# Expert stage: the second product as three single-pass products with W2 stationary, weights split by VectorE

## The chip, the cores and the metric

One core of one Trainium2 chip runs the whole program. The metric is the device time of one execution in microseconds (us), lower is better.

## The reference

Two pre-norm layers over 16 sequences of 256 tokens and 128 channels, all in f32: linear attention, a mixture of experts, a second attention of another kind, a gated mix. The change touches only the mixture of experts, whose core is:

```
perm = xf[rev]                                   # 8192 rows, sorted by expert, (8, 1024, 128)
h  = gelu(einsum('ecd,edf->ecf', chunks, W1))    # 8 experts, 128 -> 512
eo = einsum('ecf,efd->ecd', h, W2)               # 512 -> 128
out = zeros.at[rev].add(eo * sw[:, None])        # weighed, added back to the tokens
```

## The kernel before

The program has three stages. The first (to about 105 us) does the first attention, the routing and the list `SIDX` of sorted rows. The second, the **expert stage**, goes over the 8192 sorted rows in NG = 16 steps t of G = 4 tiles of 128 rows; each expert has two steps. The third does the second attention and the gated mix. Every engine runs its own hand-written list. `run_steps(count, stages)` calls, at each step s, the stages in the order of the list, each with t = s - lag; this order is the order of the instructions on the engine, and semaphores (`F[...]`) join the engines.

In the expert stage a step t is worked on like this:

- POOL `gather_rows(t)`: four indirect DMAs bring 4 x 128 rows into `xg` (two buffers); they may start when the turned rows of t - 2 are in PSUM.
- PE `turn_rows(t)` (L1058): four transposes, `xg` to bank 0 or 1 (`xgT_ps`).
- ACT `split_x(t)` (L546) copies the bank to `xhi` in type float32r; DVE `rest_x(t)` (L855) subtracts: `xlo` = bank - `xhi`.
- PE `hidden(t)` (L1067): for each of the four blocks f of 128 hidden channels three products with 512 moving columns, W1hi by xhi, W1hi by xlo, W1lo by xhi, into bank 2 + f (`h_ps`). It waits for `xlo(t)`, for `wlo`, and for the gelu of block f of t - 1.
- ACT `gelu(t)` (L553): four gelus of 128 x 512 into `h` (two buffers).
- PE `expert_rows(t)` (L1080): the second product, with a 128 x 128 piece of `h` stationary and `W2s` moving: 16 products of plain f32 with 128 columns, which the profile records as 32 matmuls; rows come out in bank 6 or 7 (`out_ps`).
- DVE `keep_rows(t)` (L863) copies the bank to `eo`; SP `store_experts(t)` writes it to DRAM. The third stage gathers from there, after all stores.

The weights of an expert (`W1s`, `W2s`, two buffers each) are loaded by SP; ACT `split_weights` (L538) makes W1hi, DVE `rest_weights` (L848) W1lo, both in the even steps. The lists are, on PE `(hidden, 1), (turn_rows, 0), (expert_rows, 2)`; on ACT `(split_weights, 0), (split_x, 0), (gelu, 1)`; on DVE `(rest_weights, 0), (rest_x, 0), (keep_rows, 2)`; on SP `(load_weights, 0), (store_experts, 4)`.

## Time and profile before

| what | us |
|---|---|
| median of 3 runs (404.2 to 409.39) | 407.82 |
| the profiled execution, its time | 407.34 |
| its span, first to last instruction | 405.6 |
| mean granted TensorE clock, share of full | 0.924 |

The span is 1.7 us shorter than the time of its own execution; the rest lies outside the instructions. In the profile L12 is line 12 of the kernel; PE is the matmul side of TensorE, PEld its weight loads, DVE is VectorE, ACT ScalarE, POOL GpSimd, SP SyncE. A duration is that of one instruction from start to end; neighbours on an engine overlap, so the distance from start to start (the pitch below) is shorter than the duration.

### The profile page before, as it was taken

The numbers are of one execution on the slowest core, as the hardware profiler recorded it, in microseconds if no ns is written. First come the engines' busy times: TensorE is split into PE (matmuls) and PEld (weight loads), VectorE is DVE, ScalarE is ACT, GpSimd is POOL, SyncE is SP. The second block draws the span as 40 slices with busy tenths as digits, with TensorE's granted clock in tenths as the row PEclk, the third lists the DMA queues.
The fourth block names the chain that finished last, engine by engine and source line by source line (L and its number), as shares of the span: only waits on it lengthen the run. The fifth ranks groups of instructions, "written<-read, shape, count | busy, mean of one in ns | idle before, by whom it ended". The sixth has DMA issues, their size and how long they took to land.

```text
span 405.6 us, 7622 instructions
## 1 busy us (share of the span) xinstructions
PE 343.5 (85%) x2436; PEld 311.6 (77%) x2436; DVE 246.0 (61%) x618; ACT 232.7 (57%) x725; POOL 232.9 (57%) x379
## 2 busy tenths in 40 slices
PE   3799999736479999999999236899999999999972
PEld 2689999515259999999999225799999998999961
DVE  2499998789212313231322017999999989999900
ACT  3479998550024425342535044688888888887750
POOL 6256763530576656565600287788888888874231
PEclk9999999955569999999999758999999999999988
DMA  4112111130011441443240111011111111110011
GB/s 146 35 29 76 57 53 40 40 116 2 26 53 52 144 126 56 142 145 117 68 144 26 65 45 34 27 35 34 33 48 40 40 40 44 53 44 21 15 40 39
DMA packets 15943, 24.23 MB, mean 60 GB/s; under 512 B 3488, under 2 KB 9632, under 8 KB 15904
## 3 DMA queue, kind: packets, MB, share of 16 engines
q1 hardware_dynamic: 11808, 15.35, 11.2%
q0 software_dynamic: 4096, 8.40, 8.0%
q8 instruction: 20, 0.33, 0.3%
q14 instruction: 19, 0.16, 0.1%
HBM read 15.34 MB, written 8.39 MB: 59 GB/s over the span
## 4 chain that ended last, share of the span: by engine, by line
PE 71%; POOL 9%; DVE 7%; issue 7%; ACT 2%; DMA 1%; POOLq 0%; DVEq 0%; ACTq 0%; SPq 0%
PE psum L1130 15%; PE psum L1087 14%; PE psum L1076 4%; PE psum L1078 4%; PE psum L1077 4%; PE psum L1112 3%; PE psum L966 3%; PE psum L999 2%; POOL e L405 2%; PE psum L1123 2%; PE psum L1189 2%; POOL rstd L353 2%; PE psum L1064 2%; PE psum L1149 2%; PE psum L1204 2%
## 5 line engine op out<-in xcount | busy, mean ns | idle before, releaser
L391 POOL DMA_INDIRECT xg<-xn_dram,SIDX x64 | 61.7, 964 | 56.8 <-PE psum L1064 21.4
L405 POOL DMA_INDIRECT e<-eo_dram,EIDX x64 | 62.6, 978 | 42.6 <-DMA eo_dram<-eo 25.6
L1130 PE MATMUL psum<-ident,p 128*128 128x128 f32 x512 | 64.9, 275 | 0.0
L1130 PEld LDWEIGHTS psum<-ident,p 128*128 128x128 f32 x512 | 58.5, 142 | 1.9 <-DVE p L900 0.2
L1087 PE MATMUL psum<-W2s,h 128*128 128x128 f32 x512 | 59.6, 275 | 0.0
L1087 PEld LDWEIGHTS psum<-W2s,h 128*128 128x128 f32 x512 | 58.4, 192 | 0.1
L934 DVE TENSOR_TENSOR p<-qn,psum 128x1024 f32<-128x1024 f32 x32 | 37.6, 1217 | 4.9 <-PE psum L1149 4.8
L551 ACT ACTIVATE xhi<-psum 128x512 fp32r<-128x512 f32 x16 | 9.4, 590 | 53.2 <-PE psum L1064 53.2
L900 DVE TENSOR_TENSOR p<-qke,psum 128x1024 f32<-128x1024 f32 x32 | 38.1, 1215 | 2.6 <-ACT qke L620 2.6
L558 ACT ACTIVATE h<-psum 128x512 f32<-128x512 f32 x64 | 33.3, 608 | 2.0 <-PE psum L1078 1.7
L860 DVE TENSOR_TENSOR xlo<-psum,xhi 128x512 fp32r<-128x512 f32 x16 | 11.0, 688 | 36.6 <-ACT xhi L551 36.6
L868 DVE COPY eo<-psum 128x512 f32<-128x512 f32 x16 | 11.1, 691 | 33.5 <-PE psum L1087 33.5
L586 ACT ACTIVATE e<-e,GW 128x128 f32<-128x128 f32 x64 | 22.1, 395 | 15.3 <-DMA e<-eo_dram,EIDX 15.0
L1076 PE MATMUL psum<-xhi,W1hi 128*128 128x512 f32 x64 | 27.6, 431 | 2.8 <-DVE xlo L860 2.8
L1078 PE MATMUL psum<-xhi,W1lo 128*128 128x512 f32 x64 | 26.1, 408 | 0.0
L1077 PE MATMUL psum<-xlo,W1hi 128*128 128x512 f32 x64 | 25.9, 405 | 0.0
L570 ACT ACTIVATE scratch<-X,nmean 128x128 f32<-128x128 f32 x64 | 25.0, 393 | 0.7
L346 POOL TENSOR_SCALAR veps<-mv 128x2 f32<-128x2 f32 x32 | 7.2, 224 | 30.8 <-DVE mv L696 29.7
L353 POOL TENSOR_TENSOR rstd<-veps,neg_half 128x2 f32<-128x2 f32 x32 | 22.5, 702 | 0.0
L544 ACT ACTIVATE W1hi<-W1s 128x512 fp32r<-128x512 f32 x8 | 5.1, 634 | 28.2 <-DMA W2s<-w 28.2
L852 DVE TENSOR_TENSOR W1lo<-W1s,W1hi 128x512 fp32r<-128x512 f32 x8 | 5.6, 694 | 23.7 <-ACT W1hi L544 23.7
L437 POOL TENSOR_TENSOR rstd<-veps,neg_half 128x2 f32<-128x2 f32 x16 | 11.2, 700 | 15.2 <-ACT veps L579 15.2
(172 smaller groups left out, 887.9 us busy)
## 6 DMA issues: line engine op xcount, KB each, us to landing
eo_dram<-eo SPq DMA_DIRECT2D x16, 256.0 KB, 3.6
X<-x SPq DMA_DIRECT2D x16, 128.0 KB, 2.4
xn_dram<-xm SPq DMA_DIRECT2D x16, 128.0 KB, 1.7
W1s<-w SPq DMA_DIRECT2D x8, 256.0 KB, 2.9
W2s<-w SPq DMA_DIRECT2D x8, 256.0 KB, 3.3
out<-fin SPq DMA_DIRECT2D x16, 128.0 KB, 1.8
xg<-xn_dram,SIDX POOLq DMA_INDIRECT x64, 2.6
e<-eo_dram,EIDX POOLq DMA_INDIRECT x64, 2.6
```

What stands on the lines that cost most here:

```text
L353: pool.tensor_tensor(nb["rstd"][i][:], nb["veps"][i][:], neg_half[:], ALU.pow)\
L391: pool.indirect_dma_start(xg[i][:, j, :], None, xn_dram, bass.IndirectOffsetOnAxis(ap=SIDX[:, t * G + j:t * G + j + 1], axis=0))\
L405: pool.indirect_dma_start(e[t % 4][:, n, c, :], None, eo_dram, bass.IndirectOffsetOnAxis(ap=EIDX[:, j:j + 1], axis=0))\
L558: act.activation(h[t % 2][:, f, :], bank[2 + f], ACT.Gelu).then_inc(F["h"], 1)
L570: act.activation(scratch[i][:, n, :], X[:, t * TPB + n, :], ACT.Square, bias=nb["nmean"][i][:, n:n + 1], accum_out=square_sums[i][:, n:n + ...
L900: dve.tensor_tensor(*outer_kv(i, n), ALU.mult).then_inc(C["p1" if n else "p1_0"], 1)
L934: dve.tensor_tensor(p2[n][:].rearrange("p (d h e) -> p d h e", h=HEADS, d=HD), qn[i][:, n, :].rearrange("p (h d) -> p d h", d=HD).unsqueeze(3)
L1076: pe.matmul(bank[2 + f], hi, xhi[i][:], start=True, stop=False)
L1077: pe.matmul(bank[2 + f], hi, xlo[i][:], start=False, stop=False)
L1078: pe.matmul(bank[2 + f], lo, xhi[i][:], start=False, stop=True).then_inc(F["h_ps"], 1)
L1087: ins = pe.matmul(bank[6 + i][:, n * D:(n + 1) * D], h[i][:, f, n * P:(n + 1) * P], W2s[half][:, f * D:(f + 1) * D], start=(f == 0), stop= ...
L1130: ins = pe.matmul(dst, part, ident[:], start=(j == 0), stop=(j == len(parts) - 1), is_transpose=True)
```

## The change

The second product takes the form of the first. ACT copies every gelu output to `hhi` (float32r) right behind the gelu, after waiting for it; DVE subtracts `hlo` = `h` - `hhi`. `W2s` is split too, into `W2hi` and `W2lo`, and both weight splits are now whole on DVE. PE `expert_columns(t)` does for each f three products with 512 moving columns into bank 6, with W2 stationary, so channels come out on the partitions; DVE `keep_columns` copies them to `oT`; PE `turn_back(t)` turns them with four transposes into bank 7, a whole step later; DVE `keep_rows` copies that to `eo` as before. `h` has one buffer for each f instead of two for all; SP waits for the splits of the weights, not for the product that used them.

```
--- before.py
+++ after.py
@@ -131,7 +131,10 @@
         W2s = two("W2s", [P, FB * D])
         W1hi, W1lo = two("W1hi", [P, FF], F32R), two("W1lo", [P, FF], F32R)
         xhi, xlo = two("xhi", [P, G * P], F32R), two("xlo", [P, G * P], F32R)
-        h = two("h", [P, FB, G * P])
+        W2hi, W2lo = two("W2hi", [P, FB * D], F32R), two("W2lo", [P, FB * D], F32R)
+        h = [sb(f"h{i}", [P, G * P]) for i in range(FB)]
+        hhi, hlo = two("hhi", [P, FB, G * P], F32R), two("hlo", [P, FB, G * P], F32R)
+        oT = two("oT", [P, G * P])
         xg = two("xg", [P, G, D])
         eo = two("eo", [P, G, D])
 
@@ -234,7 +237,7 @@
         centred_ps = sem("centred_ps")
         centred_w = sem("centred_w")
         w_in = [sem(f"w_in{i}") for i in range(2)]
-        F = {n: sem("f_" + n) for n in """xgT_ps xhi xlo whi wlo h_ps h out_ps eo""".split()}
+        F = {n: sem("f_" + n) for n in """xgT_ps xhi xlo whi w2hi wlo w2lo h_ps h hhi hlo outT_ps oT out_ps eo""".split()}
         xg_in = [sem(f"xg_in{i}") for i in range(2 * G)]
         eo_stored = [sem(f"eo_stored{i}") for i in range(2)]
         e_in = [sem(f"e_in{i}") for i in range(4 * TPB)]
@@ -280,7 +283,8 @@
                 if t % 2 == 0:
                     half = t // 2 % 2
                     if t >= 4:
-                        sp.wait_ge(F["out_ps"], t - 2)
+                        sp.wait_ge(F["wlo"], t // 2 - 1)
+                        sp.wait_ge(F["w2lo"], t // 2 - 1)
                     sp.dma_start(W1s[half][:], w1[(t // 2)]).then_inc(w_in[half], 16)
                     sp.dma_start(W2s[half][:].rearrange("p (f d) -> p f d", f=FB), w2[(t // 2)])\
                         .then_inc(w_in[half], 16)
@@ -535,14 +539,6 @@
             act.wait_ge(centred_ps, 1)
             act.activation(WC[:, 0:3 * D], bank[3][:, 0:3 * D], ACT.Copy).then_inc(centred_w, 1)
 
-            def split_weights(t):
-                if t % 2 == 0:
-                    half = t // 2 % 2
-                    act.wait_ge(w_in[half], 32 * (t // 4 + 1))
-                    if t >= 4:
-                        act.wait_ge(F["h_ps"], FB * (t - 2))
-                    act.activation(W1hi[half][:], W1s[half][:], ACT.Copy).then_inc(F["whi"], 1)
-
             def split_x(t):
                 i = t % 2
                 act.wait_ge(F["xgT_ps"], t + 1)
@@ -550,15 +546,26 @@
                     act.wait_ge(F["h_ps"], FB * t - FB)
                 act.activation(xhi[i][:], bank[i], ACT.Copy).then_inc(F["xhi"], 1)
 
-            def gelu(t):
-                for f in range(FB):
+            def activate(t, blocks):
+                i = t % 2
+                if t >= 2:
+                    act.wait_ge(F["outT_ps"], t - 1)
+                for f in blocks:
                     act.wait_ge(F["h_ps"], FB * t + f + 1)
-                    if f == 0 and t >= 2:
-                        act.wait_ge(F["out_ps"], t - 1)
-                    act.activation(h[t % 2][:, f, :], bank[2 + f], ACT.Gelu).then_inc(F["h"], 1)
+                    if t >= 1:
+                        act.wait_ge(F["hlo"], FB * t - FB + f + 1)
+                    act.activation(h[f][:], bank[2 + f], ACT.Gelu).then_inc(F["h"], 1)
+                    act.wait_ge(F["h"], FB * t + f + 1)
+                    act.activation(hhi[i][:, f, :], h[f][:], ACT.Copy).then_inc(F["hhi"], 1)
+
+            def activate_first(t):
+                activate(t, (0, 1, 2))
+
+            def activate_last(t):
+                activate(t, (3,))
 
             run_steps(NG, [
-                (split_weights, 0), (split_x, 0), (gelu, 1)])
+                (activate_first, 1), (split_x, 0), (activate_last, 1)])
 
             act.wait_ge(F["h"], FB * NG)
             act.activation(spare_c[:], GW[:, 0, 0:1], ACT.Exp)
@@ -845,12 +852,21 @@
             chain(dve.tensor_scalar(GS[:], GE[:], 1.0, None, ALU.add))
             chain(dve.reciprocal(GW[:, 0, :], GS[:]))
             chain(dve.tensor_tensor(GW[:, 1, :], GE[:], GW[:, 0, :], ALU.mult))
-            def rest_weights(t):
+            def split_weights(t):
                 if t % 2 == 0:
                     half = t // 2 % 2
-                    dve.wait_ge(F["whi"], (t // 2) + 1)
+                    dve.wait_ge(w_in[half], 32 * (t // 4 + 1))
+                    if t >= 4:
+                        dve.wait_ge(F["h_ps"], FB * (t - 2))
+                        dve.wait_ge(F["outT_ps"], t - 2)
+                    dve.tensor_copy(W1hi[half][:], W1s[half][:]).then_inc(F["whi"], 1)
+                    dve.tensor_copy(W2hi[half][:], W2s[half][:]).then_inc(F["w2hi"], 1)
+                    dve.wait_ge(F["whi"], t // 2 + 1)
                     dve.tensor_tensor(W1lo[half][:], W1s[half][:], W1hi[half][:].bitcast(F32), ALU.subtract)\
                         .then_inc(F["wlo"], 1)
+                    dve.wait_ge(F["w2hi"], t // 2 + 1)
+                    dve.tensor_tensor(W2lo[half][:], W2s[half][:], W2hi[half][:].bitcast(F32), ALU.subtract)\
+                        .then_inc(F["w2lo"], 1)
 
             def rest_x(t):
                 i = t % 2
@@ -860,15 +876,39 @@
                 dve.tensor_tensor(xlo[i][:], bank[i], xhi[i][:].bitcast(F32), ALU.subtract)\
                     .then_inc(F["xlo"], 1)
 
+            def rest_hidden(t, blocks):
+                i = t % 2
+                for f in blocks:
+                    dve.wait_ge(F["hhi"], FB * t + f + 1)
+                    dve.tensor_tensor(hlo[i][:, f, :], h[f][:], hhi[i][:, f, :].bitcast(F32), ALU.subtract)\
+                        .then_inc(F["hlo"], 1)
+
+            def rest_hidden01(t):
+                rest_hidden(t, (0, 1))
+
+            def rest_hidden2(t):
+                rest_hidden(t, (2,))
+
+            def rest_hidden3(t):
+                rest_hidden(t, (3,))
+
+            def keep_columns(t):
+                i = t % 2
+                dve.wait_ge(F["outT_ps"], t + 1)
+                if t >= 2:
+                    dve.wait_ge(F["out_ps"], t - 1)
+                dve.tensor_copy(oT[i][:], bank[6]).then_inc(F["oT"], 1)
+
             def keep_rows(t):
                 i = t % 2
                 dve.wait_ge(F["out_ps"], t + 1)
                 if t >= 2:
                     dve.wait_ge(eo_stored[i], 16 * (t // 2))
-                dve.tensor_copy(eo[i][:], bank[6 + i].rearrange("p (n d) -> p n d", n=G)).then_inc(F["eo"], 1)
+                dve.tensor_copy(eo[i][:], bank[7].rearrange("p (n d) -> p n d", n=G)).then_inc(F["eo"], 1)
 
             run_steps(NG, [
-                (rest_weights, 0), (rest_x, 0), (keep_rows, 2)])
+                (split_weights, 0), (rest_hidden01, 1), (keep_rows, 3), (rest_hidden2, 1), (rest_x, 0),
+                (rest_hidden3, 1), (keep_columns, 2)])
 
             def maxima(t):
                 i = t % 2
@@ -1077,19 +1117,31 @@
                     pe.matmul(bank[2 + f], hi, xlo[i][:], start=False, stop=False)
                     pe.matmul(bank[2 + f], lo, xhi[i][:], start=False, stop=True).then_inc(F["h_ps"], 1)
 
-            def expert_rows(t):
+            def expert_columns(t):
                 i, half = t % 2, t // 2 % 2
-                pe.wait_ge(F["h"], FB * t + FB)
-                if t >= 2:
-                    pe.wait_ge(F["eo"], t - 1)
+                if t % 2 == 0:
+                    pe.wait_ge(F["w2lo"], t // 2 + 1)
+                if t >= 1:
+                    pe.wait_ge(F["oT"], t)
+                for f in range(FB):
+                    hi, lo = (w[half][:, f * D:(f + 1) * D] for w in (W2hi, W2lo))
+                    pe.wait_ge(F["hlo"], FB * t + f + 1)
+                    pe.matmul(bank[6], hi, hhi[i][:, f, :], start=(f == 0), stop=False)
+                    pe.matmul(bank[6], hi, hlo[i][:, f, :], start=False, stop=False)
+                    ins = pe.matmul(bank[6], lo, hhi[i][:, f, :], start=False, stop=(f == FB - 1))
+                ins.then_inc(F["outT_ps"], 1)
+
+            def turn_back(t):
+                i = t % 2
+                pe.wait_ge(F["oT"], t + 1)
+                if t >= 1:
+                    pe.wait_ge(F["eo"], t)
                 for n in range(G):
-                    for f in range(FB):
-                        ins = pe.matmul(bank[6 + i][:, n * D:(n + 1) * D], h[i][:, f, n * P:(n + 1) * P],
-                                        W2s[half][:, f * D:(f + 1) * D], start=(f == 0), stop=(f == FB - 1))
+                    ins = pe.transpose(bank[7][:, n * D:(n + 1) * D], oT[i][:, n * P:(n + 1) * P], ident[:])
                 ins.then_inc(F["out_ps"], 1)
 
             run_steps(NG, [
-                (hidden, 1), (turn_rows, 0), (expert_rows, 2)])
+                (hidden, 1), (turn_back, 3), (turn_rows, 0), (expert_columns, 2)])
 
             pe.wait_ge(C["heads"], 6)
             pe.wait_ge(F["eo"], NG)
```

## Rows read from the trace of the kernel before

**Rows 1.** The page, part 1: busy time (share of the span) and instructions.
```profile
PE 343.5 (85%) x2436; PEld 311.6 (77%) x2436; DVE 246.0 (61%) x618; ACT 232.7 (57%) x725; POOL 232.9 (57%) x379
```

**Rows 2.** Busy time by stretch: us, engines' busy time, granted clock, DMA, GB/s.
```profile
161.00:188.00 27.00, 27.00 (x194) 24.77 (x192) 6.73 (x10) 11.24 (x22) 15.61 (x17) 1.00 0.38 117
```

**Rows 3.** Chain that ended last, 161 to 176 us: start, us, piece.
```profile
164.84 3.57 PE psum L1087 x32
```

**Rows 4.** Timeline of PE: start us, duration us, instruction.
```profile
161.38 0.48 PE L1076 MATMUL psum<-xhi,W1hi 128*128 128x512 f32 x1
161.70 0.40 PE L1077 MATMUL psum<-xlo,W1hi 128*128 128x512 f32 x1
161.93 0.40 PE L1078 MATMUL psum<-xhi,W1lo 128*128 128x512 f32 x1
...
164.24 0.60 PE L1064 MATMUL psum<-ident,xg 128*128 128x128 f32 x4
164.67 3.74 PE L1087 MATMUL psum<-W2s,h 128*128 128x128 f32 x32
168.17 0.47 PE L1076 MATMUL psum<-xhi,W1hi 128*128 128x512 f32 x1
...
174.93 0.48 PE L1076 MATMUL psum<-xhi,W1hi 128*128 128x512 f32 x1
```

**Rows 5.** Waits, 120 to 218 us: total, times, longest.
```profile
ACT xhi L551 <- PE psum L1064: 25.4, 8, 4.2
...
POOL xg L391 <- PE psum L1064: 21.4, 11, 2.1
```

**Rows 6.** Timeline of ACT, expert stage and third stage.
```profile
165.42 0.63 ACT L544 ACTIVATE W1hi<-W1s 128x512 fp32r<-128x512 f32 x1 [4.78 <-DMA W2s<-w]
165.96 0.58 ACT L551 ACTIVATE xhi<-psum 128x512 fp32r<-128x512 f32 x1
166.43 2.05 ACT L558 ACTIVATE h<-psum 128x512 f32<-128x512 f32 x4
...
304.84 0.18 ACT L570 ACTIVATION_READ_ACCUMULATOR scratch<-X,nmean 128x1 f32 x1
305.06 0.20 ACT L579 ACTIVATE veps<-square_sum 128x2 f32<-128x2 f32 x1
```

**Rows 7.** Groups of DVE instructions: busy us, mean ns; then a pair in the timeline.
```profile
L747 DVE TENSOR_SCALAR em<-eq 128x512 f32<-128x512 f32 x16 | 6.4, 400 | 2.1 <-ACT eq L495 2.1
...
L852 DVE TENSOR_TENSOR W1lo<-W1s,W1hi 128x512 fp32r<-128x512 f32 x8 | 5.6, 694 | 23.7 <-ACT W1hi L544 23.7
...
166.08 0.69 DVE L852 TENSOR_TENSOR W1lo<-W1s,W1hi 128x512 fp32r<-128x512 f32 x1 [3.73 <-ACT W1hi L544]
166.69 0.68 DVE L860 TENSOR_TENSOR xlo<-psum,xhi 128x512 fp32r<-128x512 f32 x1
```

**Rows 8.** Timeline, POOL and DVE; last, line 391 in sum (min/median/max ns).
```profile
104.71 1.21 POOL L391 DMA_INDIRECT xg<-xn_dram,SIDX  x1 [19.63 <-DVE SIDX L836]
...
105.57 0.69 DVE L852 TENSOR_TENSOR W1lo<-W1s,W1hi 128x512 fp32r<-128x512 f32 x1
...
165.11 0.94 POOL L391 DMA_INDIRECT xg<-xn_dram,SIDX  x1 [2.09 <-PE psum L1064]
166.36 1.23 POOL L391 DMA_INDIRECT xg<-xn_dram,SIDX  x1 [0.30 <-issue]
...
L391 POOL DMA_INDIRECT xg<-xn_dram,SIDX x64: 938/944/1258, 104.7 to 202.7; - x64
```

**Rows 9.** Timeline at both ends of the expert stage.
```profile
127.52 0.48 PE L1076 MATMUL psum<-xhi,W1hi 128*128 128x512 f32 x1
...
215.57 0.48 PE L1076 MATMUL psum<-xhi,W1hi 128*128 128x512 f32 x1
...
216.55 2.67 ACT L558 ACTIVATE h<-psum 128x512 f32<-128x512 f32 x4 [1.72 <-PE psum L1078]
...
225.77 0.69 DVE L868 COPY eo<-psum 128x512 f32<-128x512 f32 x1 [2.88 <-PE psum L1087]
```

## The prediction, made before the changed kernel was run

> **What bounds the kernel now.** The page's busy shares come first: PE has 85% of the span, no other engine over 61% [rows 1]. An average can hide a stage with another limit, so the expert stage is read by itself: in a stretch of 27 us (161 to 188) PE is busy in all 27 of them at the full granted clock (1.00, the 2.4 GHz level), DVE in 6.73, ACT in 11.24 and POOL in 15.6 [rows 2]. The chain that ended last passes through nothing but PE there; per step the largest piece is the second product with 3.57 us [rows 3]. The waits tell the same from the other side: ACT waits for PE's results, POOL waits for PE to free a buffer [rows 5]. So the stage is bound by PE, and its length is the number of steps times PE's time in one.
>
> That time from the timeline of PE [rows 4]: `hidden` from 161.38 to 164.24, 2.86 us; its first product takes 0.32 to the next start (it follows plain f32 work), the others 0.23 each. `turn_rows` 0.43 (164.24 to 164.67), `expert_rows` 3.50 (164.67 to 168.17). Two steps take 174.93 - 161.38 = 13.55 us, 6.78 each; over the stage, from the hidden product of t = 2 to that of t = 15, it is (215.57 - 127.52) / 13 = 6.77 [rows 9].
>
> **The change on PE.** Removed: 3.50 us a step. Added: 12 products of the kind of `hidden` (same shapes and types) and four transposes of the kind of `turn_rows`. The order becomes `hidden`, `turn_back`, `turn_rows`, `expert_columns`. The 0.09 for the first product behind f32 work is now paid by `expert_columns`, and `hidden` follows it without: 12 x 0.23 = 2.76. Sum: 2.76 + 0.43 + 0.43 + 2.86 = 6.48 us, 0.29 less than 6.77. The new second product alone is 0.64 cheaper than the old, `hidden` 0.10; the turning back takes 0.43 of that again.
>
> **The change on ACT.** It loses the W1hi copy and gets four SBUF copies a step, each behind its own gelu. Pitches: 0.54 for an SBUF source, 0.47 for PSUM [rows 6]. A wait of ACT for its own last result costs 0.04 beyond the end (304.84 + 0.18 to 305.06) [rows 6]. Four gelus take 2.05, three pitches of 0.48 and one duration of 0.60; the copy is taken as the W1hi copy, 0.63 long. So a block is gelu 0.60 + 0.04, copy, and the next gelu 0.54 after the copy's start: 1.18 us. Count from g0, the first gelu's start; it lies 0.98 behind `hidden`'s start H (215.57 to 216.55) [rows 9]. The second stands at g0 + 1.18, the third at 2.36, `split_x` at 3.54, the last gelu at 4.02, its copy at 4.66 and done, with 0.03 for the signal, at 5.32. ACT needs 5.2 of 6.48 us: not the bound. `hidden` waits for the last gelu's bank until g0 + 4.63, long before it comes to that bank.
>
> **The change on DVE.** Per step seven instructions of 128 x 512, in even steps four more. A difference of this size lasts 0.69 and has a pitch of 0.61 (166.08 to 166.69) [rows 7]. The order is now: split of the weights (even s), `hlo` 0 and 1 of s - 1, `keep_rows(s - 3)`, `hlo` 2, `rest_x(s)`, `hlo` 3, `keep_columns(s - 2)`. PE's next `hidden` waits for `rest_x`; before, it stood first, now work is queued ahead of it, and all of that counts. Odd step, from g0: `hlo` 0 at 1.30, `hlo` 1 at 2.48, `keep_rows` 3.09, `hlo` 2 3.70, `rest_x` 4.31, its result for PE 0.74 later at 5.05, that is H + 6.03. PE comes back at H + 6.48: hidden, 0.45 spare. Then `hlo` 3 at 5.32 (its copy's end), `keep_columns` at 5.93, DVE free at 6.54, 0.06 behind the next g0.
>
> Even step: two copies and two differences come first. The trace has no f32 to float32r copy on DVE from SBUF to SBUF. Bounds: the SBUF `TENSOR_SCALAR` of 128 x 512 f32, 0.40 us [rows 7], and the difference, 0.69. I take 0.40 (one source, all in SBUF: the same form). With a pitch of 0.32, the split is 2 x 0.32 + 2 x 0.61 = 1.86; the copy of W2 between the copy and the difference of W1 fills the wait for its own result. `hlo` 0 starts at 0.06 + 1.86 = 1.92, `rest_x` at 1.92 + 4 x 0.61 = 4.36, ready for PE at H + 6.08: still hidden, 0.40 spare. With the slow copy it is 2.44 for the split and H + 6.66: 0.18 late in each of 6 even steps from t = 4 on, 1.1 us. That goes into the range. By the Trainium skill, VectorE: DVE Perf Modes, section The perf-mode tier table, a copy of f32 in SBUF runs at two elements a cycle and a `tensor_tensor` of f32 at one; the two rows agree in kind, and by it too the copy would be the fast one.
>
> **Moved waits.** SP loads the weights of the next expert when the last are split, earlier than before; nothing waits for that. `turn_back` waits for `oT` of the step before: ready some 1.2 us into the step, wanted at 2.76. `expert_columns` wants `hlo` made a step earlier. The gathers wait for `turn_rows(t - 2)`, which now comes every 6.48 us; four gathers take 4 x 1.25 = 5.0.
>
> **The ends.** The start, bound by the first gathers and by `xlo(1)`, stays. The `hidden` of t = 2 comes 0.64 earlier (2.86 for 3.50), at 126.88; that of t = 15 at 126.88 + 13 x 6.48 = 211.12, 4.45 earlier. The drain is longer. Before, `eo` of t = 15 ends at 226.46, H + 10.89 [rows 9]. Now: last `hhi` H + 0.98 + 3 x 1.18 + 1.30 = H + 5.82 (no `split_x` in between), `hlo` 3 0.61, `keep_columns(14)` 0.74: H + 7.17; `turn_back(14)` 0.43, which stands ahead of `expert_columns(15)`; that 2.86 and 0.20 to the result: H + 10.66; `keep_columns` 0.74, `turn_back` 0.67, `keep_rows` 0.69: H + 12.76 = 223.88. Against 226.46 it is 2.6 us earlier. What follows is the same work: span 405.6 - 2.6 = 403.0, that execution's time 407.34 - 2.6 = 404.7. The median of the runs is 0.5 above it: 407.82 - 2.6 = 405.2.
>
> **Rivals.**
>
> *A, the copies of the split are held up by POOL* (the other side). Against it: the first L852 started inside a gather (105.57, the gather from 104.71 for 1.21) and lasted its usual 0.69; but a copy in the fast form never stood beside a gather. For it: the two do get in each other's way, since a gather that starts inside L852 takes 1.23 instead of 0.94 [rows 7, 8], at most 1.26. If each copy waits for one whole gather, 2 x 0.94 is added to the split; 0.40 of it is hidden, 1.48 is late in 6 even steps: 8.9 us, time 405.2 + 8.9 = 414.1. From 0.83 us of blocking per expert on it is slower than before (0.40 + 2.6 / 6). Chance 0.15. The Trainium skill, SBUF — State Buffer, section Who interferes with whom, has the rule that speaks against this change: a copy in the two-port mode, or an instruction with two SBUF inputs, shares ports with GpSimd, and whoever comes second waits for the whole instruction. The longer gather agrees with it in one direction; no row here shows the other.
>
> *B, POOL held up by DVE.* Now four `hlo` a step and the splits have two SBUF inputs or are such copies. At 0.29 more for each gather POOL needs 4 x 1.54 = 6.2 a step, just inside 6.48. If one gather for each expert also meets the whole split (1.86), the pair takes 8 x 1.25 + 1.86 + 7 x 0.29 = 13.9 against 12.96, 0.9 x 6.5 = 6 us: 411. Chance 0.10, as a gather has a step in hand.
>
> *C, DVE and ACT without overlap.* If waits make every piece cost its duration (DVE 0.72, ACT block 1.31), the even step has `rest_x` ready at H + 7.7, 1.2 late, 7.4 us: 412.6. Against it: the pitches of neighbours in rows 6 and 7. Chance 0.10.
>
> *D, PE faster than the sum.* If products in one bank came at 0.21 instead of 0.23, 24 x 0.02 = 0.5 a step, 6 us: 399. Chance 0.05; nothing shows it.
>
> **How the numbers follow.** The forecast, PE-bound at 6.48 a step, has 0.60 and gives 405.2; its own range with the slow copy and the spread of the runs is 402 to 408. Reaching into A, B and C in part, the range for 8 in 10 is 401 to 411. A change of 2% is 8.2 us, about what a measurement of this kernel can tell from none. Faster by more needs D on top of luck: 0.04. Slower by more (over 416) needs A worse than its price, or A with B: 0.07. The rest, 0.89, is within 2%.
>
> **What would show it.** Right: the matmul starts of `hidden` 12.96 us apart for each expert, PE without idle time before `hidden`, DVE busy about 5 to 6 us a step. A: the weight copies over 0.5 us. B: PE waiting for gathers before `turn_rows`. C: PE waiting for `xlo` in even steps, copies of normal length. Wrong altogether would be a PE step above 6.6 with no idle time in it, so that the price of a product was misread.

## The result and the profile after the change

The changed kernel took **402.4 us** (median of 22 runs, 401.3 to 405.8) against 407.0 us for the kernel before (22 runs, 404.0 to 409.4). The ratio is 0.989, 95% interval 0.987 to 0.991: the medians are 4.6 us apart, a small move (under 2%), but clear of the noise. The forecast was 2.6 us less. So the sign and the bound held, the size did not. Single runs of one kernel lie up to 5 us apart, so where a time below comes from one run, the argument goes by the steps in its profile.

The profiled execution has a span of 399.9 us, 5.7 less than before (405.6). Not all of that is the change. The rows that split it (start us, duration us, engine, line, instruction) come from the timelines of both kernels; first the changed one:

```profile
103.35 1.22 POOL L395 DMA_INDIRECT xg<-xn_dram,SIDX  x1 [19.62 <-DVE SIDX L843]
...
125.62 0.40 PE L1116 MATMUL psum<-xhi,W1hi 128*128 128x512 f32 x1
...
208.17 0.39 PE L1116 MATMUL psum<-xhi,W1hi 128*128 128x512 f32 x1
...
220.09 0.69 DVE L907 COPY eo<-psum 128x512 f32<-128x512 f32 x1 [0.75 <-PE psum L1140]
...
223.59 0.94 POOL L409 DMA_INDIRECT e<-eo_dram,EIDX  x1 [25.38 <-DMA eo_dram<-eo]
```

and the one row of before that the rows shown ahead don't have, the first gather of the third stage:

```profile
229.26 0.94 POOL L405 DMA_INDIRECT e<-eo_dram,EIDX  x1 [25.61 <-DMA eo_dram<-eo]
```

| stretch | before | after | difference |
|---|---|---|---|
| start to the first gather of rows | 104.71 | 103.35 | -1.36 |
| first gather to `hidden` of t = 2 | 22.81 | 22.27 | -0.54 |
| `hidden` of t = 2 to that of t = 15 | 88.05 | 82.55 | -5.50 |
| `hidden` of t = 15 to the third stage's first gather | 13.69 | 15.42 | +1.73 |
| that gather to the end | 176.3 | 176.3 | 0 |

The 1.36 at the start is not the change's: that code is the same, and the run of the same changed kernel in experiment 5 has the first gather at 104.93; over the profiles of all experiments it lies anywhere from 102.9 to 105.6. The expert stage, from first gather to first gather, is 124.55 before and 120.24 after: **-4.3 us**, close to the difference of the medians. A step of the steady part is 88.05 / 13 = 6.77 before and 82.55 / 13 = 6.35 after; 6.48 was forecast.

In what follows H is the start of a step's `hidden`, a segment is the time from the start of one piece of work on PE to the start of the next, and a pair is two steps, that is one expert.

The stage is still bound by PE. Its busy times in a stretch of 27 us (columns as in [rows 2]: stretch, PE, PEld, DVE, ACT, POOL, granted clock, DMA share, GB/s):

```profile
154.00:181.00 27.00, 27.00 (x141) 22.78 (x140) 22.72 (x38) 21.89 (x40) 16.68 (x17) 1.00 0.42 128
```

PE is busy in all 27 at the full granted clock as in [rows 2], but DVE went from 6.73 to 22.72 and ACT from 11.24 to 21.89. By the page, over the whole program, PE lost 8.6 us of busy time and DVE gained 60 [rows 1]:

```profile
PE 334.9 (84%) x2180; PEld 295.3 (74%) x2180; DVE 306.0 (77%) x722; ACT 268.9 (67%) x781; POOL 235.3 (59%) x379
```

The waits from 120 to 212 us (who waits for whom: total, times, longest):

```profile
DVE hlo L883 <- ACT hhi L559: 15.3, 26, 1.1
POOL xg L395 <- PE psum L1104: 15.1, 11, 1.5
PE psum L1116 <- DVE xlo L876: 1.4, 1, 1.4
```

POOL still waits 15.1 us for PE [rows 5], so the gathers are ahead of it. PE waits once for DVE, at t = 1, in the start of the stage.

One even step in the timeline: PE at the start of each segment, DVE where it splits the weights and `x`, and a gather beside it:

```profile
157.62 1.12 POOL L395 DMA_INDIRECT xg<-xn_dram,SIDX  x1 [0.30 <-issue]
...
158.45 0.55 DVE L862 CAST W1hi<-W1s 128x512 fp32r<-128x512 f32 x1
158.92 0.41 DVE L863 CAST W2hi<-W2s 128x512 fp32r<-128x512 f32 x1
...
162.86 0.68 DVE L876 TENSOR_TENSOR xlo<-psum,xhi 128x512 fp32r<-128x512 f32 x1
163.76 0.39 PE L1116 MATMUL psum<-xhi,W1hi 128*128 128x512 f32 x1
...
166.51 0.60 PE L1140 MATMUL psum<-ident,oT 128*128 128x128 f32 x4
166.95 0.60 PE L1104 MATMUL psum<-ident,xg 128*128 128x128 f32 x4
167.30 0.48 PE L1129 MATMUL psum<-hhi,W2hi 128*128 128x512 f32 x1
...
170.12 0.39 PE L1116 MATMUL psum<-xhi,W1hi 128*128 128x512 f32 x1
```

`hidden` 2.75 (163.76 to 166.51), `turn_back` 0.44, `turn_rows` 0.35, `expert_columns` 2.82. And `xlo` is complete at 163.54, barely 0.2 ahead of PE's product at 163.76 where 0.40 was forecast. This lead of DVE's result over PE is called the cover below: by so much DVE may become slower before PE waits.

### The profile page after: what moved, and what is told of

The parts are those of the page before. It is cut to its first block, busy times and chain, and to the rows that moved or that the text cites. A ratio compares the mean times of both kernels' runs of the same rounds, so it can differ in the third digit from the quotient of the medians.

```text
span 399.9 us, 7353 instructions
## 1 busy us (share of the span) xinstructions
PE 334.9 (84%) x2180; PEld 295.3 (74%) x2180; DVE 306.0 (77%) x722; ACT 268.9 (67%) x781; POOL 235.3 (59%) x379
## 4 chain that ended last, share of the span: by engine, by line
PE 69%; POOL 9%; DVE 8%; issue 7%; ACT 3%; DMA 2%; POOLq 0%; DVEq 0%; ACTq 0%; SPq 0%
PE psum L1182 15%; PE psum L1116 4%; PE psum L1118 4%; PE psum L1117 4%; PE psum L1131 3%; PE psum L1129 3%; PE psum L1130 3%; PE psum L1164 3%; PE psum L1006 3%; POOL e L409 2%; PE psum L1175 2%; PE psum L1039 2%; PE psum L1241 2%; POOL rstd L357 2%; PE psum L1201 2%
## 5 line engine op out<-in xcount | busy, mean ns | idle before, releaser
L395 POOL DMA_INDIRECT xg<-xn_dram,SIDX x64 | 64.0, 999 | 50.5 <-DVE SIDX L843 19.6
L883 DVE TENSOR_TENSOR hlo<-h,hhi 128x512 fp32r<-128x512 f32 x64 | 43.5, 688 | 20.3 <-ACT hhi L559 19.9
L557 ACT ACTIVATE h<-psum 128x512 f32<-128x512 f32 x64 | 37.7, 589 | 18.8 <-PE psum L1118 18.0
L559 ACT ACTIVATE hhi<-h 128x512 fp32r<-128x512 f32 x64 | 40.5, 633 | 2.0
L1116 PE MATMUL psum<-xhi,W1hi 128*128 128x512 f32 x64 | 26.2, 409 | 2.8 <-DVE xlo L876 2.8
L1129 PE MATMUL psum<-hhi,W2hi 128*128 128x512 f32 x64 | 26.3, 411 | 0.0
L1131 PE MATMUL psum<-hhi,W2lo 128*128 128x512 f32 x64 | 25.0, 391 | 0.0
L1130 PE MATMUL psum<-hlo,W2hi 128*128 128x512 f32 x64 | 25.0, 391 | 0.0
L547 ACT ACTIVATE xhi<-psum 128x512 fp32r<-128x512 f32 x16 | 9.3, 583 | 22.1 <-PE psum L1104 22.0
L627 ACT ACTIVATE qke<-qk,rstd 128x256 f32<-128x256 f32 x32 | 16.0, 506 | 5.4 <-POOL rstd L433 4.3
```

What stands on the lines that cost most here:

```text
L395: pool.indirect_dma_start(xg[i][:, j, :], None, xn_dram, bass.IndirectOffsetOnAxis(ap=SIDX[:, t * G + j:t * G + j + 1], axis=0))\
L557: act.activation(h[f][:], bank[2 + f], ACT.Gelu).then_inc(F["h"], 1)
L559: act.activation(hhi[i][:, f, :], h[f][:], ACT.Copy).then_inc(F["hhi"], 1)
L883: dve.tensor_tensor(hlo[i][:, f, :], h[f][:], hhi[i][:, f, :].bitcast(F32), ALU.subtract)\
L1116: pe.matmul(bank[2 + f], hi, xhi[i][:], start=True, stop=False)
L1129: pe.matmul(bank[6], hi, hhi[i][:, f, :], start=(f == 0), stop=False)
```

## The experiments

The theory: the stage is PE's own time in a step, the gain is that time's fall, and the DVE and ACT chain lies just behind it. Every diff is against the changed kernel. Experiments 1 to 4 and 6 to 8 were timed once each, the others six times.

**1 and 2. What lies right behind PE?** Both leave the turning back out (`eo` then holds columns where rows belong), and banks 6 and 7 take turns. The second also gives the copies of the weights back to ACT.

```diff
             run_steps(NG, [
-                (hidden, 1), (turn_back, 3), (turn_rows, 0), (expert_columns, 2)])
+                (hidden, 1), (turn_rows, 0), (expert_columns, 2)])
```

> Leaves out turning the columns back (rows of eo are then columns of the product); VectorE keeps all its instructions, keep_rows copies the same bank a second time, banks 6 and 7 alternate. Measured in the changed kernel: two steps of hidden are 12.70 us apart. Theory 1, PE is the only bound and has room behind it: four transposes less, 0.44 a step, two steps take 11.8. Theory 2, DVE and ACT stand right behind PE: the xlo of the even step is ready 6.19 us after the last hidden's start, PE comes at 6.35; with a shorter PE step DVE falls behind from step to step pair, as the split of the weights no longer starts with the new hidden but 1.5 us later. Then the odd step takes 5.9, the even step 6.6 to 6.7: a pair of 12.5 to 12.6, and the idle time of PE stands before hidden, released by xlo.

Measured: time 400.1, steps of 6.06 and 6.61 in turn, 12.67 a pair (from the starts of the `hidden` products). The waits from 127 to 205 us:

```profile
PEld psum L1114 <- DVE xlo L876: 6.3, 12, 0.8
PE psum L1114 <- DVE xlo L876: 2.4, 6, 0.4
```

PE's segments would add up to 5.9. It stands idle for `xlo`, more so in steps that split weights. Taking 0.43 a step off PE thus brings 0.03 in a settled pair (12.70 to 12.67) and 0.6 from `hidden` of t = 2 to that of t = 15: DVE and ACT are the next bound, at once. The time is shorter by more because the drain is: from `hidden` of t = 15 to the third stage 12.71 in place of 15.42, with no turning back in it.

> As e1_no_turn, and the two copies of the weights (W1hi, W2hi) go to ACT at the head of its even step, where it waits over 1.1 us for the first block anyway. Theory 2 (DVE's split is what holds e1): DVE is relieved of 0.8 us in each even step, xlo comes at 5.86, PE is the bound again with 5.92: a pair of 11.9 to 12.0. Theory 1 expects no difference from e1, both at 11.8. If e1 stays long for another reason (the ACT chain), this run stays where e1 is, at 12.5 or above.

```diff
+                    act.activation(W1hi[half][:], W1s[half][:], ACT.Copy).then_inc(F["whi"], 1)
+                    act.activation(W2hi[half][:], W2s[half][:], ACT.Copy).then_inc(F["w2hi"], 1)
...
-                    dve.tensor_copy(W1hi[half][:], W1s[half][:]).then_inc(F["whi"], 1)
-                    dve.tensor_copy(W2hi[half][:], W2s[half][:]).then_inc(F["w2hi"], 1)
```

Measured: time 396.4, steps 6.06 and 6.10, 12.17 a pair. The timeline of one step, from `hidden` to the next:

```profile
163.36 0.50 PE L1122 MATMUL psum<-xhi,W1hi 128*128 128x512 f32 x1
...
168.66 0.68 DVE L884 TENSOR_TENSOR xlo<-psum,xhi 128x512 fp32r<-128x512 f32 x1
169.41 0.48 PE L1122 MATMUL psum<-xhi,W1hi 128*128 128x512 f32 x1
```

`xlo` ends at 169.34, 5.98 behind `hidden`, and PE starts 0.07 later. With the wait bare this is the chain of the prediction: first gelu at H + 1.04 (0.98 forecast), second `hlo` 2.45 later (2.48), `rest_x` 1.81 behind it (1.83), its result to PE 0.75 (0.74). That is 6.05 where 6.03 was forecast. So the pair is not the 11.9 to 12.0 of the expectation, in which PE was the bound again. From `hidden` of t = 2 to t = 15 it is 79.10, 3.4 less than in the changed kernel; another 2.7 of the shorter time is the drain, as in experiment 1.

**3. Which step has how much cover?** One more DVE instruction with two SBUF inputs (pitch 0.61) for each expert.

```diff
                     dve.wait_ge(w_in[half], 32 * (t // 4 + 1))
+                    dve.tensor_tensor(ballast[:], W1s[half][:], W2s[half][:], ALU.add)
```

> The changed kernel with one more VectorE instruction of 128 x 512 (pitch 0.61) ahead of each split of the weights, its result unused. Theory of the prediction, corrected by the trace after: the even step has 0.16 us of cover (xlo ready at 6.19, PE at 6.35), so 0.45 of the 0.61 shows: a pair of 13.15 instead of 12.70, some 2.7 us in all. If the cover were the 0.40 of the prediction, a pair of 12.9. Rival, PE alone binds with room behind it: no change at 12.70.

Measured: steps 6.47 and 6.72, 13.19 a pair, time 406.1. The end of an even step in the timeline:

```profile
171.84 0.39 PE L1118 MATMUL psum<-xhi,W1hi 128*128 128x512 f32 x1
...
177.82 0.68 DVE L878 TENSOR_TENSOR xlo<-psum,xhi 128x512 fp32r<-128x512 f32 x1
178.56 0.50 PE L1118 MATMUL psum<-xhi,W1hi 128*128 128x512 f32 x1 [0.23 <-DVE xlo L878]
```

Of 0.61 us, 13.19 - 12.70 = 0.49 became time. So the cover in the changed kernel is some 0.1 to 0.2 us, not 0.40, and one such instruction for each expert costs the stage 3.6 us (123.87 against 120.24).

**4. Is it DVE's copies that hold anything?** The copies of the weights on ACT, the turning back kept; the diff is the one above.

> The changed kernel with the copies W1hi and W2hi on ACT, at the head of its even step, instead of on DVE: the choice of VectorE for the copies is undone. DVE is relieved of 0.8 us in the even step. Theory, PE binds at 6.34 in both steps: a pair of 12.70 as before the edit, no more than 0.5 us in all. Rival, the chain through DVE binds in even steps of the changed kernel (its xlo is ready only 0.1 us before PE wants it): the pair falls below 12.6.

Measured: steps 6.33 and 6.34, 12.67 a pair, time 403.1. The waits from 127 to 208 us have one of PE for `xlo`:

```profile
PEld psum L1124 <- DVE xlo L884: 0.3, 1, 0.3
```

With about 0.5 us more room in the even steps (6.61 against 6.10 in experiments 1 and 2) the step stays what PE's segments are. From `hidden` of t = 2 to t = 15 it is 82.50, against 82.55. The changed kernel's 6.35 is PE's time; who makes the copies is worth nothing, as long as PE has the turning back to do.

**5. The same kernel again**, for the size and for the start of the program.

> The changed kernel itself, beside the next run on the same chip. The stage costs 6.34 a step on PE instead of 6.77, the time is 0.989 of before. If 1.2 us of the 5.7 us between the two profiled spans came by chance from the part ahead of the expert stage (its list of rows was ready at 102.8 instead of 104.2), the start of that stage will lie anywhere between 102.5 and 105 in further profiles of both kernels, and the ratio stays at 4.4 us; if the change causes it, the changed kernel's profiles all lie near 102.8.

Measured: 402.7 (6 runs) against 406.7 (11 runs), ratio 0.989, 0.986 to 0.993. The profiled execution has the stage at 119.90, steps 6.33 to 6.39, and its first gather at:

```profile
104.93 1.22 POOL L395 DMA_INDIRECT xg<-xn_dram,SIDX  x1 [19.62 <-DVE SIDX L843]
```

**6. What does the switch between f32 and float32r cost?** The turning back goes last, so that PE changes between the two kinds four times a step, not twice.

```diff
-                (split_weights, 0), (rest_hidden01, 1), (keep_rows, 3), (rest_hidden2, 1), (rest_x, 0),
+                (split_weights, 0), (rest_hidden01, 1), (keep_rows, 4), (rest_hidden2, 1), (rest_x, 0),
...
-                (hidden, 1), (turn_back, 3), (turn_rows, 0), (expert_columns, 2)])
+                (hidden, 1), (turn_rows, 0), (expert_columns, 2), (turn_back, 3)])
```

> The order on PE is hidden, turn_rows, expert_columns, turn_back: the same instructions, but float32r work now begins behind plain f32 work twice in a step instead of once; keep_rows moves one step later on VectorE. Theory A of the prediction, each such change costs 0.09 on PE: a step of 6.44, a pair of 12.88. Theory B, the 0.32 of the first product was only a shift in the recorded starts, and the change of type is free: a pair of 12.70.

Measured: time 420.9, but its undisturbed steps are 6.41 to 6.44. One of them in the timeline of PE:

```profile
139.67 0.48 PE L1116 MATMUL psum<-xhi,W1hi 128*128 128x512 f32 x1
142.52 0.60 PE L1104 MATMUL psum<-ident,xg 128*128 128x128 f32 x4
142.87 0.48 PE L1129 MATMUL psum<-hhi,W2hi 128*128 128x512 f32 x1
145.73 0.60 PE L1140 MATMUL psum<-ident,oT 128*128 128x128 f32 x4
146.08 0.48 PE L1116 MATMUL psum<-xhi,W1hi 128*128 128x512 f32 x1
```

The float32r segments are 2.85 and 2.86, against 2.73 and 2.82 in the changed kernel, and both f32 segments are 0.35, not 0.43: the last transpose has 0.03 to the next start where the others have 0.11. A float32r segment behind f32 work is thus 0.09 to 0.13 dearer than the 2.73 of one that follows float32r work, and the f32 segment ahead of it 0.08 cheaper. Two switches to float32r a step, not one, cost 0.08 in sum (6.41 against 6.33); the one of the changed kernel costs by the same terms 0.01 (0.09 - 0.08). Why the second is dearer isn't shown. Nor need it be the change of kind: in experiment 2 `hidden` stands behind float32r work and a short wait, and its first product takes 0.32 all the same.

The stage as a whole takes 136.5, 16 us more, and the switches are 1 of them. The rest is another thing: `keep_rows` one step later held SP at the store of `eo` (L295), and behind it in SP's queue stood the weights of the next expert. SP waits there 68.9 us for `eo` from 120 to 225 us, and the other waits of that stretch show what follows:

```profile
DVE W1hi L862 <- DMA W2s<-w: 13.6, 5, 3.0
PE psum L1140 <- DVE eo L907: 7.4, 5, 1.9
```

For the stage's total this run is confounded. The segments are read from steps ahead of 146 us, which have no such wait.

**7. Does `rest_x` have to stand behind `hlo`?** It is put first again, as the kernel before had it, and `keep_rows` behind all four differences.

```diff
-                (split_weights, 0), (rest_hidden01, 1), (keep_rows, 3), (rest_hidden2, 1), (rest_x, 0),
-                (rest_hidden3, 1), (keep_columns, 2)])
+                (split_weights, 0), (rest_x, 0), (rest_hidden01, 1), (rest_hidden2, 1), (rest_hidden3, 1),
+                (keep_rows, 3), (keep_columns, 2)])
```

> The changed kernel with the order on DVE undone: split of the weights, rest_x(s), the four differences of s - 1, keep_rows, keep_columns; no instruction more or less on any engine. By the same steps as in the prediction: rest_x waits for ACT's third block until g0 + 4.16, everything else stands behind it, keep_columns(s - 2) ends at H + 9.5, while turn_back of that t is wanted at H + 6.34 + 2.73 = H + 9.07. Theory, the order matters by the transposes: PE waits 0.4 a step before turn_back, a step of 6.75, a pair of 13.5, about 5.5 us more than the changed kernel. Rival, the order is worth nothing (DVE has 23 per cent idle): a pair of 12.7.

Measured: steps 6.45 and 6.65, 13.10 a pair, time 405.8, stage 123.25. The wait before `turn_back` is there, but a step grew by 0.2, half of what was worked out:

```profile
172.94 0.68 DVE L900 COPY oT<-psum 128x512 f32<-128x512 f32 x1
173.67 0.66 PE L1140 MATMUL psum<-ident,oT 128*128 128x128 f32 x4
```

`x` is ready only when ACT has made `xhi`, behind three gelus. DVE stood waiting for it with `hlo` 0 and 1 queued behind, and `oT` came too late for `turn_back`. The order as a whole is worth 3 us of the stage, most of the change's gain; what `keep_rows` has in it was not tried by itself.

**8. Is one long product the right form?** `h` stationary and W2 moving, three single passes, no turning back: 48 products of 128 columns in place of 12 of 512 and four transposes.

```diff
-                    pe.matmul(bank[6], hi, hhi[i][:, f, :], start=(f == 0), stop=False)
-                    pe.matmul(bank[6], hi, hlo[i][:, f, :], start=False, stop=False)
-                    ins = pe.matmul(bank[6], lo, hhi[i][:, f, :], start=False, stop=(f == FB - 1))
...
+                        pe.matmul(dst, hhi[i][:, f, cols], hi, start=(f == 0), stop=False)
+                        pe.matmul(dst, hlo[i][:, f, cols], hi, start=False, stop=False)
+                        ins = pe.matmul(dst, hhi[i][:, f, cols], lo, start=False, stop=(f == FB - 1))
```

> The split second product in the form of the kernel before: a 128 x 128 piece of hhi or hlo stationary, 128 columns of W2hi or W2lo moving, 48 float32r products a step, rows come out at once; no transposes back and no oT. It tells what the turned form is for. By the weight loads, which the transposes of 128 columns show at 0.11 us a piece, 48 cost 5.2 us: a step of 8.3, 30 us slower. If a float32r product of 128 columns costs as much as a plain f32 one (two records of 0.11), 10.7: a step of 13.8, 115 us slower. Rival, the passes alone count (a quarter of the 0.23 of 512 columns, 0.06 each): 2.8, and this form without transposes would be the better one, a step of 5.9 held at 6.1 by the chain through ACT and DVE.

Measured: time 439.4, 8.57 a step, the second product 5.39 (149.68 to 155.07), that is 0.112 for each of 48. A quarter of the columns takes half of 0.23:

```profile
149.68 0.31 PE L1131 MATMUL psum<-W2hi,hhi 128*128 128x128 f32 x1
149.82 0.28 PE L1132 MATMUL psum<-W2hi,hlo 128*128 128x128 f32 x1
...
155.07 0.44 PE L1116 MATMUL psum<-xhi,W1hi 128*128 128x512 f32 x1
```

So the 0.43 of `turn_back` buys 5.39 - 2.82 = 2.57, or 2.1 net of itself.

**9. Can the longer drain be had back?** In `turn_back`, `keep_columns` and `keep_rows` the last step uses banks of its own (0 and 1), and t = 14 is turned back behind the second product of t = 15.

```diff
-                (hidden, 1), (turn_back, 3), (turn_rows, 0), (expert_columns, 2)])
+                (hidden, 1), (turn_back_steady, 3), (turn_rows, 0), (expert_columns, 2), (turn_back_drain, 3)])
```

> The changed kernel with another end: the last expert_columns goes to bank 0, which is free by then, so it need not wait for oT of t = 14, and stands ahead of turn_back(14) on PE; the last turn_back goes to bank 1; VectorE copies the last columns ahead of the rows of t = 14. In the changed kernel eo of t = 15 ends 12.6 us behind the start of its hidden products. By the same steps it is now: last hlo at H + 6.5, its three products and their result 0.9: 7.4, columns copied 8.2, turned 8.85, rows copied 9.6. Theory: the drain is on the path, 3.0 us less, 399.4 if the changed kernel stands at 402.4. Rival: something else holds the first gathers of the third stage (the stores of eo), less than 1 us.

Measured: 402.7 (401.3 to 404.2), ratio 0.990, 0.986 to 0.993: no faster than the changed kernel. The expectation had 3.0 us less. The drain did get shorter:

```profile
218.48 0.69 DVE L907 COPY eo<-psum 128x512 f32<-128x512 f32 x1 [0.15 <-PE psum L1150]
...
222.00 0.94 POOL L409 DMA_INDIRECT e<-eo_dram,EIDX  x1 [23.82 <-DMA eo_dram<-eo]
```

`hidden` of t = 15 is at 208.19, so `eo` ends at H + 10.98 (12.61 before this edit, 9.6 expected), and the third stage starts 1.6 us earlier. But from there to the end it takes 178.2 instead of 176.3. Two stretches at the same distance (20 to 28 us behind the first gather), here and in the changed kernel:

```profile
242.00:246.00 4.00, 2.76 (x15) 2.10 (x13) 2.15 (x5) 2.28 (x8) 2.24 (x4) 0.82 0.13 34
246.00:250.00 4.00, 3.45 (x18) 3.46 (x19) 4.00 (x5) 0.38 (x1) 3.23 (x4) 0.61 0.12 33
```

```profile
243.59:247.59 4.00, 2.21 (x16) 1.74 (x16) 2.94 (x6) 2.21 (x8) 2.96 (x4) 1.00 0.13 34
247.59:251.59 4.00, 3.73 (x33) 3.43 (x32) 4.00 (x6) 1.35 (x4) 3.02 (x4) 1.00 0.14 35
```

PE's granted clock is 0.82 and 0.61 where it was 1.00, part of it at the half level (1.2 GHz), and in the second stretch PE has 18 pieces of work where it had 33. DVE waits for PE there. Up to 19 us behind the first gather its instructions stand at the same distance in both kernels (L971 here and L963 there at 19.2); then the same product, here and in the changed kernel:

```profile
254.85 2.35 DVE L982 TENSOR_TENSOR p<-qn,psum 128x1024 f32<-128x1024 f32 x2 [0.59 <-PE psum L1219]
```

```profile
254.55 2.35 DVE L974 TENSOR_TENSOR p<-qn,psum 128x1024 f32<-128x1024 f32 x2 [0.37 <-PE psum L1201]
```

That is 32.85 behind the first gather against 30.96: 1.9 later. The gain was given back there.

**10. Was that chance?** The same kernel profiled and timed again.

> The kernel of e8_short_drain once more. There the drain was 1.6 us shorter (H of t = 15 to the first gather of the third stage 13.8 instead of 15.4), but the rest of the program took 178.2 us instead of 176.2, with the granted clock at half until 20 us behind that gather instead of 16 to 18. Theory, chance: where the clock comes back varies from one execution to the next; the rest takes 176 to 177.5 here, and the median lies 1 to 1.6 us under the changed kernel's 402.7. Rival, the longer idle of PE holds the clock down every time: the rest is over 177.5 again and the median at 402.7.

Measured: 402.2 (401.2 to 403.4), ratio 0.989, 0.985 to 0.992; from the third stage's first gather (222.13) to the end (400.4) 178.3 again, with clocks of 0.80 and 0.63 in the two stretches. So it is no chance of one profile. The profiles of this study fall into two groups by the clock's own records, counted from the first gather of the third stage. In six (before, the changed kernel twice, experiments 1, 2 and 4) the clock comes back from its half level at 19.0 to 19.9 us, stays at 1.00 to 32 us at least, and the rest takes 175.8 to 176.6. In the other eight it comes back at 20.1 to 22.1, falls again at 23.6 to 25.5 for 3 to 4 us, and the rest takes 177.2 to 179.5. A half-level stretch further on, at 33 to 36 us, is in three of the six too (the second run of the changed kernel, experiments 2 and 4), and their rest is no longer than that of the others.

Counted from the start of the program, the clock comes back at 243.5 and 243.8 in the two profiles of the changed kernel and at 243.4 and 243.7 in those of the short drain: the gathers came 1.5 to 2.8 us earlier, the clock did not. What sets that moment is not shown; over all 14 profiles it is not the same.

**11 and 12. Does work for PE in the pause keep the clock up?** A hundred transposes of the identity into a bank that nobody reads, ahead of the third stage; then the same with fillers between the first gathers too, on top of the short drain.

```diff
             pe.wait_ge(C["heads"], 6)
+            for _ in range(100):
+                pe.transpose(bank[5][:, 0:P], ident[:], ident[:])
             pe.wait_ge(F["eo"], NG)
```

> The changed kernel with 100 transposes of the identity into an unused bank behind the last turn_back, while PE waits 12.4 us for the first rows of the third stage: 100 x 0.11 = 11 us of work that nobody needs. Theory, the half clock in the first 16 to 20 us of the third stage is on the path: the granted clock stays at 1.00 there, and gather to end falls from 176.2 to 173.5 to 175; time 400 to 402. Rival, the fill of that stage waits for gathers and vector work, not for PE: the clock is up, the time unchanged within 1 us.

Measured: 403.6 (401.3 to 404.6), ratio 0.990, 0.986 to 0.993. The stretches from the first gather on:

```profile
224.20:228.20 4.00, 4.00 (x39) 4.00 (x38) 0.00 (x0) 0.18 (x1) 3.08 (x4) 1.00 0.13 33
...
240.20:242.20 2.00, 2.00 (x10) 1.89 (x11) 2.00 (x4) 0.96 (x3) 1.70 (x2) 0.50 0.11 31
...
248.20:252.20 4.00, 3.13 (x18) 3.13 (x19) 4.00 (x4) 0.60 (x2) 3.15 (x5) 0.69 0.07 18
```

The clock stays at 1.00 through the first pause, falls to the half level 15 us into the stage all the same, and the rest takes 178.6, not the 173.5 to 175 of the theory. No gain. Two things are to be read from it. PE has a second pause that the transposes don't cover, 4.6 us before 240.19 (3.0 before 239.57 in the changed kernel), and the fall to the half level stands within 1 us of its end. And the clock was full for the first 15 us, where it was at the half level for most of them in the changed kernel, yet the gathers up to 18 us and the instructions of ACT and DVE from 15 to 18 us stand at the same distance from the first gather in both, within 0.2 in the median: up to there the clock isn't on the path, as the rival had it.

> The short drain, the late filler, and 24 + 6 such transposes before and between the first turned rows and before hidden of t = 0. Theory: the clock is back before hidden of t = 0, its 12 products take 2.8 instead of 4.2 to 5.1 us and the turned rows behind them 0.45: 1.5 to 2.3 us less up to hidden of t = 1. With the short drain (1.6) and e9's gain a time of 397 to 400, ratio 0.976 to 0.983. Rival: if the clock does not rise earlier, the early filler costs up to 0.5 us.

Measured: 401.1 (398.6 to 403.3), ratio 0.985, 0.980 to 0.990. Its median is the lowest of all kernels that do the whole work, but the interval overlaps that of the changed kernel, so it isn't shown to be better. The early filler did not reach its aim: the clock is 1.00 at 107 to 109 us but 0.50 again from 111 to 115, when `hidden` of t = 0 runs (PE was busy for 0.66 of the 2 us from 107 to 109, ahead of the fall), and from the first gather to `hidden` of t = 1 it is 16.1 (16.1 to 16.2 without). The rest takes 178.1.

## Why the prediction was right in kind and short in size

**PE stays the bound, its time per step is the gain: right.** PE has no idle time in the steady part, and experiment 4 takes the copies off DVE without making the step any shorter.

**The sum for PE, 6.48: here it failed.** The step that failed is the price of PE's step, 6.48 where 6.34 was measured, above all its term for `turn_rows`. The terms against the timeline (medians of start to start):

| segment | before | forecast | measured |
|---|---|---|---|
| `hidden` | 2.84 | 2.76 | 2.73 |
| `turn_back` | - | 0.43 | 0.43 |
| `turn_rows` | 0.43 | 0.43 | 0.36 |
| second product | 3.49 | 2.86 | 2.82 |
| step | 6.77 | 6.48 | 6.34 |

Three terms were off by 0.03 to 0.07, all to the same side. The largest is `turn_rows`. Its 0.43 was read in front of f32 work [rows 4]. In the new order float32r work follows it, and then its segment is 0.36; in experiment 6 both f32 segments are 0.35. The forecast moved the 0.09 to `expert_columns` and forgot its counterpart, which had been inside the 3.50 of `expert_rows`: that segment, too, stood ahead of a switch, and in the trace of before its last product has 0.03 to the start of `hidden` where the 31 others have 0.11 each. The step must be priced as a cycle: each switch has a dear side and a cheap side. The rest is in the products: in `hidden` of the kernel before they came at 0.230 in the mean after the first, in both segments of the changed kernel at 0.227 to 0.228; with the 0.23 taken that is 24 x 0.003 = 0.07. Why these are faster isn't shown. Together 0.14 a step. Over the 13 steps 84.2 was forecast and 82.55 measured, 1.7 less: the whole of the missing gain (4.3 measured, 2.6 forecast). The 402.4 lies 2.8 under the forecast 405.2; the other 1 us is that the forecast started from 407.8, the median of three runs, where 22 have 407.0.

**Rival D** (products at 0.21, 6 us) named the right side but not the size or the cause: 0.227, not 0.21. It got 0.05.

**ACT: right.** First gelu at H + 0.94 (0.98), blocks of 1.17 (1.18), 21.89 of 27 us busy, that is 5.2 of 6.35 a step (5.2 of 6.48).

**DVE: the chain right, the cover too large.** The odd step's H + 6.03 is confirmed bare by experiment 2. In even steps `xlo` reaches PE at H + 6.16 to 6.19 where 6.08 was worked out. The first of the two copies lasts 0.55, not 0.40 (min, median and max ns of 8, then the times of the first and last):

```profile
L862 DVE CAST W1hi<-W1s x8: 546/548/575, 104.2 to 196.5; 128x512 fp32r<-128x512 f32 x8
...
L863 DVE CAST W2hi<-W2s x8: 406/406/409, 104.7 to 197.0; 128x512 fp32r<-128x512 f32 x8
```

Since PE also comes 0.13 earlier than forecast, 0.40 shrank to 0.16 or less. It was still above zero, so this miss cost next to nothing (82.50 without the copies in experiment 4, 82.55 with them), but it halves what anybody may still add to DVE.

**Rival A** (copies held by POOL) came in a small size. Its sign was "weight copies over 0.5 us", and the first one is. Its gather runs from 157.62 to 158.74, into the copy from 158.45. The same pair in the timeline of experiment 5, where the gather starts later and outlasts the copy:

```profile
121.55 1.11 POOL L395 DMA_INDIRECT xg<-xn_dram,SIDX  x1 [0.30 <-issue]
121.76 0.42 DVE L862 CAST W1hi<-W1s 128x512 fp32r<-128x512 f32 x1
```

and of experiment 7, where none runs beside it:

```profile
172.34 0.94 POOL L395 DMA_INDIRECT xg<-xn_dram,SIDX  x1 [0.30 <-issue]
173.53 0.41 DVE L862 CAST W1hi<-W1s 128x512 fp32r<-128x512 f32 x1
```

The same holds for all 88 such first copies on DVE in the timelines (the changed kernel, experiments 1, 3 and 5 to 12, eight each): 0.55 to 0.58 where a gather ends 0.29 to 0.37 after the copy's start, 0.41 to 0.47 otherwise. So a copy is held for 0.14, not for a whole gather of 0.94, and that for one copy of an expert and under the cover: the price was 0, not 8.9 us. The rule cited from the Trainium skill, SBUF — State Buffer, section Who interferes with whom, agrees in that the two hinder each other in both directions, but not in size: at 158.45 the rest of the gather was 0.29 long, and the copy did not wait even for that.

**Rival B** (POOL late): gathers of 999 ns in the mean where the page of before has 964, and POOL waits 15.1 us for PE, so it did not come. **Rival C** (no overlap on ACT and DVE): ruled out by the block of 1.17.

**The copy's form: right.** 0.41 against 0.69 for the difference. The Trainium skill's tier table (VectorE: DVE Perf Modes, section The perf-mode tier table), two elements a cycle for an f32 copy in SBUF and one for a `tensor_tensor`, agrees with these two rows.

**The ends: right.** `hidden` of t = 2 was forecast 0.64 earlier, measured 0.54; `eo` of t = 15 ends at 220.78, H + 12.61 (12.76); the drain is 1.73 longer (1.87).

**The chances.** 402.4 lies inside 401 to 411 and "within 2%" had 0.89. But the range leaned to the slow side, where A, B and C stood, and the truth was near its fast edge. And 2% was too coarse for what can be told from none: with 22 runs of each kernel the interval of the ratio is 0.4% wide, so even 4 us are clear of the noise.

## What to carry to other kernels

Where one engine is the bound and its work is re-ordered, price the whole cycle from start to start, and re-price a segment when the kind of work behind it changes, not only when the kind ahead of it does. Ask next what stands right behind the bound: here it was 0.2 us away, so the next 0.43 off PE's step was worth 0.6 us over 13 steps, the copies off DVE alone 0.05, and both together 3.4. And a gain at a stage's end is only a gain if the next stage runs as before; look at the granted clock at the same distance from its start.

## What the runs showed of the hardware

- Where PE goes from plain f32 to float32r products, the float32r segment is 0.09 to 0.13 us dearer and the f32 work ahead looks 0.08 cheaper. One such switch a step costs 0.01 net (changed kernel), a second one 0.08 (experiment 6).
- A float32r product of 128 columns with its own weight load takes 0.112 us, one of 512 columns 0.227.
- A fast f32 copy on DVE (0.41 us) lasts 0.14 longer when a gather of POOL ends about 0.3 us after its start; when the gather ends later or isn't there it takes 0.41 to 0.47.
- The granted clock is at its half level from 17 to 19 us behind the third stage's first gather in all 14 profiles. In the eight in which it comes back after 20 us it falls again between 23 and 26 us, and the rest of the program is 1 to 3 us longer. Both profiles of the short drain and both kernels with fillers are among them, both of the changed kernel aren't. What decides it is not shown.
